# A Mamba stage with its projection two tiles further ahead, its convolution on TensorE and fewer products on GpSimd

### Which function is being tuned?

```python
proj = hidden_states @ W_in.T                 # 1024 -> 2 x 2048
u, gate = jnp.split(proj, 2, axis=-1)
x = causal depthwise convolution of u, K = 4  # conv_general_dilated, one filter per channel
u = silu(x + conv_b)
ssm_p = u @ Wx.T                              # 2048 -> 64 + 16 + 16
dt, Bm, Cm = jnp.split(ssm_p, [R, R + N], axis=-1)   # each then an RMS norm over its own width
delta = softplus(dt @ Wdt.T + dt_bias)
def step(state, xs):                          # lax.scan over the 512 tokens
    d_t, B_t, C_t, u_t = xs
    dA = jnp.exp(d_t[..., None] * A)
    state = dA * state + (d_t * u_t)[..., None] * B_t[:, None, :]
    y_t = jnp.einsum('bdn,bn->bd', state, C_t)
    return (state, y_t)
y = (ys + u * D_param) * silu(gate)
return y @ W_out.T
```

### What was edited?

- A step projects tile q + 18 rather than q + 16. Two tiles of the second sequence are projected in two steps of their own before the first scan; the step of its own at each change of sequence is gone. The norm of B, C and dt moves to the last scan but one of a sequence (`norm`), and the loads of B, C and the projection's input are spread over the last three scans.
- Beside a scan, the raw u is copied to SBUF and the four taps are four FP32 matmuls with diagonal 128x128 weights, read from DRAM with the tile's other weights; silu with the bias reads PSUM. The three tap instructions of VectorE stay in the steps that only project.
- VectorE now multiplies group 2 with C; GpSimd keeps 3 and 7.
- TensorE does the gate half of the projection in two halves (at groups 4 and 5) rather than in three parts (at 5, 6 and 7).

```diff
-    SB = (2, 3, NG - 1)
+    LEAD = PAIRS + 1
+    SB = (3, NG - 1)
...
+        u_raw = m.sb("u_raw", [P, TAPS - 1 + L])
+        taps = m.sb("taps", [P, 2, TAPS, P])
...
         def schedule(eng, step, between, start):
...
             start(0, 0)
+            for s in range(2):
+                step(s, None, PAIRS, 1, ahead=True)
...
-                step(0, last, last + lead if both else None, b, nxt=True)
-                if both:
-                    step(1, None, last + lead, b + 1, early=True)
-                step(1, last, None, b, nxt=both, close=both)
+                pair = PAIRS * b + PAIRS - 2
+                step(0, pair, lead(pair, ahead), b, nxt=True)
+                step(1, pair, lead(pair, ahead), b, nxt=True, last_x=ahead)
+                step(0, pair + 1, lead(pair + 1, ahead_last), b, nxt=True, norm=ahead)
+                step(1, pair + 1, lead(pair + 1, ahead_last), b, nxt=ahead, close=True)
...
 # sync: input of the projection for the next sequence
+            def next_xln(b, half):
+                sp.wait_ge((gh_mm, g_mm)[half], DT * b)
+                sp.sem_inc(sp_passed, 1)
+                load_xln(b, half)
...
 # tensor
+            def convolve(s, q):
+                pe.wait_ge(raw_ok, q + 1)
+                for k in range(TAPS):
+                    mm = pe.matmul(p_in[:], taps[:, s, k, :], u_raw[:, TAPS - 1 - k:TAPS - 1 - k + L],
+                                   start=(k == 0), stop=(k == TAPS - 1))
+                mm.then_inc(conv_mm, 1)
...
-            G_AT = {5: (0, 1, 2), 6: (3, 4, 5), 7: (6, 7)}
+            G_AT = {4: range(KH // 2), 5: range(KH // 2, KH)}
...
                         if j in G_AT:
                             if 0 in G_AT[j]:
-                                pe.wait_ge(tap_ok, TAPS * (2 * pi + s + 2))
+                                pe.wait_ge(un_ok, 2 * pi + s + 2)
                             in_mm(s, 1, G_AT[j], g_mm)
...
+                    if pi is not None and j == 1:
+                        convolve(s, q)
+                    if norm and j == 6:
+                        mean_square(b + 1)
                     add_group(q, j)
...
 # scalar
+            def keep_raw(s, pi, q):
+                act.wait_ge(u_mm, 2 * pi + s + 1)
+                act.wait_ge(conv_mm, q + 1)
+                nc.scalar.copy(u_raw[:, TAPS - 1:], p_in[:]).then_inc(raw_ok, 1)
+
+            def silu_conv(s, pi, q):
+                act.wait_ge(conv_mm, q + 2)
+                act.wait_ge(u_st[s], 16 * (pi + 1))
+                act.wait_ge(w_used, 2 * pi + s + 1)
+                nc.scalar.activation(u_new[:, s], p_in[:], ACT.Silu,
+                                     bias=wx[:, s, CONV_B:CONV_B + 1]).then_inc(un_ok, 1)
...
+                exps(q, s, 4)
+                if pi is not None:
+                    keep_raw(s, pi, q)
+                exps(q, s, 5)
+                if nxt:
+                    soft_part(*after(s, ps))
+                exps(q, s, 6)
+                if pi is not None:
+                    silu_conv(s, pi, q)
+                    nc.scalar.preload_act_table_set(LOG_EXP)
+                if norm:
+                    square(b + 1)
+                exps(q, s, 7)
...
 # vector
-                    if pi is not None and j == 4:
-                        for k in range(1, TAPS):
-                            tap(s, pi, k)
-                    if nxt and j == (7 if close else 4):
+                    if nxt and j == 4:
                         delta_add(*after(s, ps))
```

More of the change, by code:

```diff
@@ L31 @@
 WU = KH * 2 * P
-WP = WU + XP + P
-PAR = N + TAPS + 3
-CONV_W, CONV_B, DT_B, D_SKIP = N, N + TAPS, N + TAPS + 1, N + TAPS + 2
+XC = XP + TAPS + 1
+CONV_W, CONV_B = XP, XP + TAPS
+WP = WU + XC + P
+PAR = N + 1
+D_SKIP = N
 NEG = -3.0e38
@@ L410, in mamba_phase @@
         g_mm = m.sem("g_mm")
+        gh_mm = m.sem("gh_mm")
         dt_mm = m.sem("dt_mm")
@@ L417, in mamba_phase @@
         tap_ok = m.sem("tap_ok")
+        raw_ok = m.sem("raw_ok")
+        conv_mm = m.sem("conv_mm")
         abs_ok = m.sem("abs_ok")
@@ L450, in schedule, with sequence, lead @@
             start(0, 0)
[L452 to L455, removed]
-                    for s in range(2):
-                        step(s, PAIRS * b + i, PAIRS * b + i + lead if both else None, b, nxt=True)
-                step(0, last, last + lead if both else None, b, nxt=True)
-                if both:
-                    step(1, None, last + lead, b + 1, early=True)
-                step(1, last, None, b, nxt=both, close=both)
-            with eng.Fori(0, BATCH - 1) as b:
-                sequence(b, True)
-            sequence(BATCH - 1, False)
+            for s in range(2):
+                step(s, None, PAIRS, 1, ahead=True)
+            def sequence(b, ahead, ahead_last):
+                def lead(pair, more):
+                    return pair + LEAD if more else None
+                with eng.Fori(0, PAIRS - 2) as i:
+                    for s in range(2):
+                        step(s, PAIRS * b + i, lead(PAIRS * b + i, ahead), b, nxt=True)
+                pair = PAIRS * b + PAIRS - 2
[3 more added lines that the diff above has]
+                step(1, pair + 1, lead(pair + 1, ahead_last), b, nxt=ahead, close=True)
+            with eng.Fori(0, BATCH - 2) as b:
+                sequence(b, True, True)
+            sequence(BATCH - 2, True, False)
+            sequence(BATCH - 1, False, False)
         def after(s, ps):
@@ L477, in load_w @@
                 sp.dma_start(w[:, s].bitcast(F32), one(scr["w"], dt)[:, :, 0:WU]).then_inc(w_ld[s], 16)
-                sp.dma_start(wx[:, s], one(io["wpack"], dt)[:, WU:WU + XP]).then_inc(w_ld[s], 16)
+                sp.dma_start(wx[:, s], one(io["wpack"], dt)[:, WU:WU + XC]).then_inc(w_ld[s], 16)
+                sp.dma_start(taps[:, s], one(io["taps"], dt)).then_inc(w_ld[s], 16)
             def load_small(s, dt):
@@ L502, in load_u, with scanned @@
                 sp.dma_start(u[:, s], one(scr["u"], 2 * pair + s)).then_inc(u_ld[s], 16)
[L504 to L513, removed]
+            def scanned(s, ps, next_small):
+                sp.wait_ge(y_ok, 2 * ps + s + 2)
+                sp.sem_inc(sp_passed, 1)
+                if next_small is not None:
+                    load_small(s, next_small)
+                    load_u(s, ps + 1)
+                sp.dma_start(one(scr["y"], 2 * ps + s), y[:, s]).then_inc(y_st[s], 16)
@@ new lines, in projected, with next_weights, step @@
+            def projected(s, pi):
+                sp.wait_ge(un_ok, 2 * pi + s + 2)
+                sp.dma_start(one(scr["u"], 2 * pi + s), u_new[:, s]).then_inc(u_st[s], 16)
+                sp.wait_ge(gn_ok, 2 * pi + s + 2)
+                sp.dma_start(one(scr["g"], 2 * pi + s), g_new[:]).then_inc(g_st, 16)
+            def next_weights(s, pi, dt):
+                sp.wait_ge(w_used, 2 * pi + s + 3)
+                sp.sem_inc(sp_passed, 1)
+                load_w(s, dt)
+            def step(s, ps, pi, next_w, next_small):
+                scanned(s, ps, next_small)
@@ L514, in step @@
                 if pi is not None:
[L515 to L518, removed]
+                    projected(s, pi)
                     if next_w is not None:
-                        sp.wait_ge(w_used, 2 * pi + s + 3)
-                        sp.sem_inc(sp_passed, 1)
-                        load_w(s, next_w)
@@ L524, in between, with store_bc @@
[L524 to L528, removed]
+                        next_weights(s, pi, next_w)
+            def store_bc(b):
                 sp.wait_ge(xn_ok, b + 1)
                 sp.dma_start(one(scr["bc"], b), xn[R:XP, :]).then_inc(bc_st, 16)
[L533 to L551, removed]
@@ new lines, in load_b, with load_c @@
+            def load_b(b, j, again=True):
+                if again:
+                    sp.wait_ge(db_ok, NG * (DT * b - 1) + j + 1)
+                    sp.sem_inc(sp_passed, 1)
+                broadcast(b_all, b_ld, 0, b, j)
+            def load_c(b, j, again=True):
+                if again:
+                    if j in SB:
+                        sp.wait_ge(hc_pool, len(SB) * (DT * b - 1) + nth[j] + 1)
+                    else:
+                        sp.wait_ge(hc_ok, ND * (DT * b - 1) + nth[j] + 1)
+                    sp.sem_inc(sp_passed, 1)
+                broadcast(c_all, c_ld, N, b, j)
@@ L553, in _, with broadcast @@
+            def broadcast(all_, ld, first, b, j):
+                src = one(scr["bc"], b)[first + G * j:first + G * j + G, :]
+                sp.dma_start(all_[:, G * j:G * j + G, :].rearrange("p n l -> p (n l)"),
+                             src.rearrange("(o n) l -> o (n l)", o=1).partition_broadcast(P)
+                             .rearrange("p o n -> p (o n)")).then_inc(ld[j], 16)
             sp.wait_ge(zeroed, 1)
@@ L573, in alone @@
                     load_wf(1 - s, i + 1 + s)
-                step(s, None, i, None, None, False)
-                load_par(s, i + 1)
+                projected(s, i)
```

(166 more changed lines are left out.)

31 lines of the change are left out of this document (13 added, 18 removed).

### Where does the old version spend its time?

One profiled execution on the slowest core, in us unless ns is written; L12 is line 12 of the kernel. 1 busy time (PEld: TensorE's weight loads), 2 busy tenths in 40 slices (PEclk: granted clock), 3 DMA queues, 4 the chain that ended last, 5 costly groups with the idle time before them and its releaser, 6 DMA issues. The chain is left out here.

```text
span 5542.2 us, 71015 instructions
## 1 busy us (share of the span) xinstructions
PE 4476.4 (81%) x21544; PEld 3597.0 (65%) x21544; DVE 4195.5 (76%) x3508; ACT 2597.1 (47%) x4600; POOL 3481.1 (63%) x1572
## 2 busy tenths in 40 slices
PE   8795887788688688868868886885554799998999
PEld 4474675667566566757656665664444688886777
DVE  7635997999799799979979998997997333334444
ACT  1244665666566566556656655664444211112221
POOL 1005997999799799979979987997998000000000
PEclk9997888988788788878878887887666999999999
DMA  9995334333533533343353334333001554542211
GB/s 289 341 320 198 116 119 161 122 118 119 185 118 118 186 116 119 116 166 118 118 186 118 118 130 167 118 119 108 25 22 40 172 142 144 150 137 89 72 71 61
DMA packets 421542, 755.48 MB, mean 136 GB/s; under 512 B 57361, under 2 KB 273329, under 8 KB 382274
## 3 DMA queue, kind: packets, MB, share of 16 engines
q1 hardware_dynamic: 412290, 721.48, 38.3%
q0 software_dynamic: 4608, 16.78, 0.9%
q10 hardware_dynamic: 4608, 16.78, 0.7%
HBM read 535.25 MB, written 219.69 MB: 136 GB/s over the span
## 5 line engine op out<-in xcount | busy, mean ns | idle before, releaser
L630 POOL TENSOR_TENSOR ssm_db<-ssm_du,ssm_b_all 128x1024 f32<-128x1024 f32 x1024 | 2403.1, 2380 | 176.6 <-DVE ssm_h L981 76.8
L696 PE MATMUL ssm_p_y<-ssm_ident,ssm_h 128*128 128x128 f32 x8192 | 1350.0, 328 | 759.8 <-POOL ssm_h L637 705.1
L696 PEld LDWEIGHTS ssm_p_y<-ssm_ident,ssm_h 128*128 128x128 f32 x8192 | 1205.0, 173 | 917.6 <-POOL ssm_h L637 788.6
L981 DVE TENSOR_TENSOR_SCAN ssm_da<-ssm_da,ssm_db 128x1024 f32<-128x1024 f32 x640 | 1460.3, 2282 | 118.0 <-ACT ssm_da L821 68.6
L680 PE MATMUL ssm_p_in<-ssm_xln,ssm_w 128*128 128x512 f32 x5592 | 1470.7, 413 | 83.3 <-DMA ssm_wx<-in_wpack 38.4
L821 ACT ACTIVATE ssm_da<-ssm_delta,ssm_par 128x511 f32<-128x511 f32 x2048 | 1327.2, 679 | 0.0
L680 PEld LDWEIGHTS ssm_p_in<-ssm_xln,ssm_w 128*128 128x128 f32 x5592 | 1059.4, 196 | 331.6 <-issue 83.0
L637 POOL TENSOR_TENSOR ssm_h<-ssm_h,ssm_c_all 128x1024 f32<-128x1024 f32 x384 | 902.0, 2365 | 179.0 <-DVE ssm_h L981 177.5
L981 DVE TENSOR_TENSOR_SCAN ssm_h<-ssm_da,ssm_db 128x1024 f32<-128x1024 f32 x384 | 863.1, 2275 | 50.7 <-ACT ssm_da L821 31.3
L991 DVE TENSOR_TENSOR ssm_h<-ssm_da,ssm_c_all 128x1024 f32<-128x1024 f32 x640 | 783.4, 1224 | 97.0 <-PE ssm_p_y L696 75.6
L1148 PE MATMUL out_p_o<-out_wo_hl,out_y_hl 128*128 128x512 f32 x3072 | 707.9, 393 | 46.2 <-DVE out_wo_hl L1219 36.1
(11 more groups left out here) (129 smaller groups left out, 3323.9 us busy)
## 6 DMA issues: line engine op xcount, KB each, us to landing
ssm_w<-w_scratch SPq DMA_DIRECT2D x112, 2048.0 KB, 8.1
xln_scratch<-emb_xhl SPq DMA_DIRECT2D x32, 1024.0 KB, 8.6
ssm_xln<-xln_scratch SPq DMA_DIRECT2D x16, 2048.0 KB, 12.3
w_scratch<-ssm_w SPq DMA_DIRECT2D x16, 2048.0 KB
u_scratch<-ssm_u_new SPq DMA_DIRECT2D x128, 256.0 KB, 3.2
g_scratch<-ssm_g_new SPq DMA_DIRECT2D x128, 256.0 KB, 3.5
ssm_u<-u_scratch SPq DMA_DIRECT2D x128, 256.0 KB, 2.9
ssm_b_all<-bc_scratch SPq DMA_DIRECT2D x64, 512.0 KB, 8.4
```

Of the source, the lines that this page charges most:

```text
L630: pool.tensor_tensor(db[:, j % DR], du[:, s:s + 1, :].to_broadcast([P, G, L]), b_all[:, G * j:G * j + G, :], ALU.mult).then_inc(db_ok, 1)
L696: mm = pe.matmul(p_y[:, at], h[:, j % HR, n_, at], ident[:], is_transpose=True, start=(j == 0 and n_ == 0 and t == 0), stop=(j == NG - 1 a ...
L981: dve.tensor_tensor_scan(at.rearrange("p n l -> p (n l)"), da[:, j % 2].rearrange("p n l -> p (n l)"), db[:, j % DR].rearrange("p n l -> p ...
```

### How long did it take before?

| | before |
|---|---|
| median of 3 runs (lowest to highest) | 5552.0 us (5549.16 to 5554.48) |
| profiled execution: its own time / span in the trace | 5544.31 us / 5542.2 us |
| busy over the span: PE, DVE, ACT, POOL | 4476.4, 4195.5, 2597.1, 3481.1 us |
| the Mamba stage, by the `du` products of its 128 tiles | first start 447.3 us, last start 4240.4 us |

### Did it help?

The edit saved 5.5% of the run time.

The changed kernel takes 5247.65 us (median; 5242.57 to 5249.11) against 5550.58 us (5546.31 to 5554.48): ratio 0.9453, 95% interval [0.9436, 0.9469], 303 us less. The profiled execution spans 5241.0 us against 5542.2. All of it lies in the scans: from the first `du` product to the last it is 3490.4 us (445.89 to 3936.29) against 3793.1.

What follows compares the result with a forecast made beforehand. VectorE and GpSimd were taken to share the bound in the Mamba scans, with TensorE coming level with VectorE after. Gains of 140 + 24 + 140 less 25, about 280 us, gave 5270 us, range 5190 to 5350.

Steps and rivals of the forecast that it cites:

- The quiet step: In the Mamba scans beside a projection: steps of 26.6 us, 1.25 us gained in each of 112 steps, 140 us.
- 1.0 us less work on VectorE: In a scan step, VectorE loses three taps of 0.74 us (2.2 us) and gains one product of 1.22 us.
- The base of 26.5 us: VectorE's busy time per scan step before the change, 323.64 / 12.2 us, forecast to become about 25.5 us.
- come level at 26.8 us: In scan steps, four FP32 products add up to 4.1 us to TensorE's 22.7, bringing it level with VectorE.
- The strongest way to a slower kernel: TensorE's in-order waits stretch scan steps to 29.5 us; 112 steps lose 185 us, about 5600 us; chance of slower 0.04.
- The last sequence: The 16 scans without a projection lose only GpSimd's product and gain about 1.5 us each, 24 us.
- The changes of sequence: Lone projection and norm wait go at seven crossings; colliding loads keep 10 us, so 7 x 20 = 140 us gained.
- The two projections before the first scan: Before the first scan, two added projections cost about 25 us, set against the gains.

### Why was the prediction right?

The forecast was 5270 us (5190 to 5350) and faster; measured were 5247.65 us. The two sources of the gain, smoother changes of sequence and shorter steps (a step is the scan of one tile; a quiet step is one away from a change of sequence), were the right ones, and each shows in steps of its own. What sets the step now, and what the last sequence gains, the forecast had wrong, and some of its errors cancelled.

**The main cause.** Two things carry the 303 us. The new schedule alone, with taps and products where they were, took 5376.5 us, 172 us less than the 5548.6 us that the kernel before took beside it: a change of sequence, which cost 36 us over quiet steps, costs 15 in it. Moving work between engines gives the other 129 us, from 5376.5 to 5247.65, as a quiet step falls from 27.65 to 26.48 us. The moves of work without the new schedule were not run, so what they are worth by themselves stays open.

**The two moves of work pay in full only together.** With the convolution on TensorE but group 2's product with C (one of a tile's eight) left to GpSimd, GpSimd was busy for 324.0 of 326.4 us and the step stayed at 27.20 us: 52 us gained over the schedule alone. With group 2 on VectorE but the taps left there too, VectorE was busy for 340.2 of 344.5 us and the step rose to 28.71 us: 66 us lost. Together they gained 129 us. Before, VectorE and GpSimd stood level at 27.1 and 27.0 us of a 27.83 us step. Relieving VectorE alone leaves GpSimd's 27.0 us as they were, and only the waiting beside them shrinks, from 0.6 to 0.2 us a step; relieving GpSimd alone puts its product on VectorE, which was already full.

**The quiet step** was forecast at 26.6 us and measured at 26.48. The forecast counted 1.0 us less work on VectorE (three taps of 0.74 us out, a product of 1.22 us in); the trace shows 27.14 to 26.19 us, 0.95 less. The base of 26.5 us that it started from was too low, because its 340 us took in the end of a change of sequence in which VectorE waits: the quiet value is 27.14. That gave 25.5 us for VectorE after, where 26.19 was measured, but TensorE was put at about 26.8 us beside it, so the step came out nearly right by luck: two errors cancelled. It is VectorE alone that sets the step now: it is busy for 314.3 of 317.8 us and its recorded waits are 1.2 us in twelve steps. With the three taps back on it, its work rose by 2.16 us and the step by 2.23 us.

**TensorE** was forecast to come level at 26.8 us, or less if denser work held the clock nearer to 1.0. The second was so: the clock in quiet steps rose from 0.88 to 1.00, and the engine's busy time by only 1.58 us a step, to 25.05, although the diagonal products take 3.7. Most of that rise goes with the convolution: from 0.90 with the new schedule alone to 0.98 with the convolution on TensorE added, to 0.92 with only group 2 moved. The strongest way to a slower kernel, that waits for the raw copy and for silu in the midst of TensorE's work stretch a step to 29.5 us, did not come: those waits are 0.4 and 3.5 us in twelve steps. TensorE's room is not large, though, about 1.9 us a step: with the diagonal products done twice the step went to 28.13 us and VectorE waited 1.7 us a step for TensorE.

**The last sequence** was forecast to gain 1.5 us a step from GpSimd's lost product. It gained 0.5 (322.74 / 12 = 26.90 to 316.78 / 12 = 26.40 us). This is the term of the sum that failed: it left out that VectorE takes the product over without losing any taps there, and so rises from 25.1 to 26.2 us and becomes the bound. Group 2's product alone does it: these steps take 26.88 us with the new schedule alone and with the convolution moved, and 26.40 us as soon as that product is on VectorE.

**The changes of sequence** were forecast to gain 20 us each, seven times. The one from the third to the fourth sequence gained 35.9 - 16.8 = 19.1 us. The size is partly luck: the forecast counted the crossing step alone, 30.3 us over the others, and left out the step behind it, and it kept 10 us where 16.8 remain, so it was about 6 us short on both sides. It laid what remains to the loads; but the crossing step of 33.79 us has a DMA share of 0.25, and only the one behind it, 33.31 us, has 0.99, so loads in flight do not explain both. The change to the last sequence gained more, its two steps going from 59.68 and 32.48 to 28.72 and 27.02 us; no further projection and no loads for it run beside it now.

**The two projections before the first scan** were forecast to cost 25 us and cost about 6: the first two steps went from 49.35 + 29.95 to 54.86 + 27.72 us, 3.3 us more where quiet steps would have been 2.7 less. In the first 28 us of scans TensorE ran nothing before, while loads came in at 359 GB/s; with the projections it is busy for 20.5 of the first 29 us. The start, kernel before and kernel after, busy time of each engine, clock, DMA share and GB/s:

```profile
447.00:475.00 28.00, 0.00 (x0) 0.00 (x0) 13.93 (x8) 8.27 (x18) 16.46 (x8) 0.50 0.96 359
```

```profile
446.00:475.00 29.00, 20.49 (x76) 15.82 (x77) 9.10 (x7) 5.86 (x11) 13.85 (x7) 0.78 1.03 411
```

Added up: 112 x 1.35 = 151 us from quiet steps, 6 x 19 + 34 = 148 from the changes of sequence, 8 from the last sequence and 6 lost at the start give about 301 us, against 302.7 us between the first and the last `du` product. The forecast of the last sequence was 16 us too high; those of the quiet steps (140 us for 151), the changes of sequence (140 for 148) and the start (25 us lost for 6) were together 38 us too low, which is the 22 us by which the whole was off. What else makes up the 15 to 17 us that a change of sequence still costs stays open.

### What carries over to other kernels?

Where two engines are level, cost a move of work on both of them, in a stretch without disturbed steps: here one move that unloads VectorE gained 52 us and one that passes work from GpSimd to VectorE lost 66, and both together gained 129, so either half tried alone would have been misjudged. Recount the level for every regime of the kernel, as the stage without the projection had no taps to lose and gained a third of what was forecast. Work that runs once per outer iteration in a step of its own can be pushed far enough ahead to join the regular steps: here, with the norm and the loads moved too, that was worth 172 us, and the longer start that it asked for cost 6 us in place of the 25 us forecast, as much of it fell into time in which TensorE had been idle.

### What did the runs show of the hardware?

TensorE paid for more than half of its new work (1.58 us more busy time a step for 3.7 us of new products) by running at a higher clock. In the kernel before, it waited for GpSimd's products with C, and after two such waits the transposes that add up the products ran at half speed; timeline of PE (start, length, count, idle before) in the kernel before, and then in the changed one:

```profile
2216.26 1.09 PE L696 MATMUL ssm_p_y<-ssm_ident,ssm_h 128*128 128x128 f32 x8 [3.64 <-POOL ssm_h L637]
2218.57 3.67 PE L696 MATMUL ssm_p_y<-ssm_ident,ssm_h 128*128 128x128 f32 x16 [1.22 <-POOL ssm_h L637]
```

```profile
1413.41 1.91 PE L736 MATMUL ssm_p_y<-ssm_ident,ssm_h 128*128 128x128 f32 x16
1415.59 1.09 PE L736 MATMUL ssm_p_y<-ssm_ident,ssm_h 128*128 128x128 f32 x8 [0.27 <-POOL ssm_h L677]
```

Sixteen transposes took 3.67 us after the two waits, at a granted clock of 0.50, and 1.91 us without them, at 1.00: the levels of 1.2 and 2.4 GHz. Over twelve quiet steps the 768 transposes fell from 122.8 to 96.9 us and the 576 projection matmuls from 151.7 to 143.4 us, with the granted clock at 1.00. Their rows in the kernel before:

```profile
L680 PE MATMUL ssm_p_in<-ssm_xln,ssm_w 128*128 128x512 f32 x576 | 151.7, 413 | 1.5 <-issue 1.5
...
L696 PE MATMUL ssm_p_y<-ssm_ident,ssm_h 128*128 128x128 f32 x768 | 122.8, 321 | 50.8 <-POOL ssm_h L637 50.8
```

The Trainium skill, page "TensorE: Matmul & The Clock Gate", section "What's actually happening", says that the default state is throttled and activity releases the throttle; the trace agrees (0.50 in the first 28 us of scans before, where TensorE ran nothing; 0.88 with 50.8 us of waits for GpSimd before the transposes in twelve quiet steps, 1.00 with 6.7). The sum of these waits does not settle the clock by itself, though: with only group 2 moved to VectorE they were 63.4 us at a clock of 0.92, with only the convolution moved 30.0 us at 0.98.

One product of a 128x1024 FP32 tile with C costs 2.37 us on GpSimd and 1.22 us on VectorE, a ratio of 1.94 (VectorE reads the state from PSUM, GpSimd from SBUF). The Trainium skill, page "GPSIMD Engine Reference", section "3.1 Elementwise — side-by-side cycle accounting", gives a ratio of 1.96 for an FP32 `tensor_tensor` add of 2048 elements; the trace agrees within 2% for this multiplication of 1024 elements a partition.
